# Moving a ScalarE copy behind the second gate, and convolving B and C in PSUM with tap-weighted projections

### Which function is being tuned?

```python
# x: (16, 512, 128) float32
xn = layernorm(x)
# s: a mixer block on xn
h0 = rmsnorm(xn, norm1_w)
z, xBC, dt_raw = split(h0 @ in_proj_w.T, [256, 544])       # 4 heads x 64, 16 states
xBC = silu(conv_b + sum(pad(xBC, 3)[:, k:k+512] * conv_w[:, k] for k in range(4)))
u, B, C = split(xBC, [256, 272]);  B, C = B/|B|, C/|C|
dt = softplus(dt_raw + dt_bias);  A = exp(A_log)
# a scan over 512 steps: S = 1/(1 + dt^2 A); w = S (w - dt A y + dt B u); y = y + dt w; o = y . C
o = (scan + D * u) * silu(z)
h = xn + o @ out_proj_w.T
s = h + (silu(rmsnorm(h, norm2_w) @ gate_w.T) * (rmsnorm(h, norm2_w) @ up_w.T)) @ down_w.T
# g: an int8 projection of xn with a scale per token, then silu
g = silu(quantised(xn) @ weight_q.T * scales + bias)
return x + s * g
```

### What was edited?

Two things. ScalarE's copy of the own query blocks (`place_own_queries`) moves, in the stages with both parts, from ahead of the gates to behind the second gate and the second half of the scaling of the quantised branch; in the first stage it stays where it was. And B and C are projected four times, with weights that hold the product of the projection and one tap of the convolution (`wbc`, built once at the start), over features shifted by that tap, accumulated in Y; VectorE's three taps and ScalarE's first one go, and SiLU reads Y with the bias. The projections now wait for both sequences' features at once, and the start loads one more tensor (64 KB) and has one more VectorE product.

```diff
@@ -80,6 +80,7 @@
 
 
         win = sb("win", [P, 2 * DI + 2 * NS])
+        wbc = sb("wbc", [P, TAPS, 2 * NS])
         wrep = sb("wrep", [P, HL])
         wgu = sb("wgu", [P, 2, NF])
         wo = sb("wo", [P, 2, P])
...
@@ -544,7 +545,7 @@
                     pe.wait_ge(ff_ready, 3 * k + 3 + b)
                     down(k, b)
 
-            pe.wait_ge(scaled_first, 2)
+            pe.wait_ge(scaled_first, 3)
             pe.wait_ge(act_set, 7)
             pe.wait_ge(pool_set, POOL_SET_FIRST)
 
...
@@ -564,12 +565,14 @@
                 if cur and has_n:
                     project_sequence(W1, win[:, P:DI], par, 1).then_inc(z_mm, 1)
                 if has_n:
-                    for j in range(4):
-                        b, t0 = divmod(BCW * j, SEQ)
-                        if t0 == 0:
-                            pe.wait_ge(xrT_ready, 2 * n + b + 1)
-                        i_ = mm(Y[32 * j:32 * j + 32, 0:BCW + TAPS - 1], win[:, 2 * DI:2 * DI + 2 * NS],
-                                xrT[:, nxt, b, t0:t0 + BCW + TAPS - 1], start=True, stop=True)
+                    for b in range(BP):
+                        pe.wait_ge(xrT_ready, 2 * n + b + 1)
+
+                    for i in range(TAPS):
+                        for j in range(4):
+                            b, t0 = divmod(BCW * j, SEQ)
+                            i_ = mm(Y[32 * j:32 * j + 32, 0:BCW], wbc[:, i, :], xrT[:, nxt, b, t0 + i:t0 + i + BCW],
+                                    start=(i == 0), stop=(i == TAPS - 1))
                     i_.then_inc(bc_mm, 1)
                     if cur:
                         pe.wait_ge(kc_in, DEC * (k + 1))
...
@@ -792,9 +795,7 @@
 
                     act.wait_ge(bc_mm, n + 1)
                     reused(act, bcn_ready, n)
-                    A(bc[:], Y[:, TAPS - 1:TAPS - 1 + BCW], ACT.Identity, bias=c(C_BCB), scale=c(C_BCW + TAPS - 1)).then_inc(bc_tap, 1)
-                    act.wait_ge(bc_conv, 3 * n + 3)
-                    A(bc[:], bc[:], ACT.Silu).then_inc(bc_silu, 1)
+                    A(bc[:], Y[:, 0:BCW], ACT.Silu, bias=c(C_BCB)).then_inc(bc_silu, 1)
                     act.wait_ge(bc_silu, n + 1)
                     A(bcs[:], bc[:], ACT.Square).then_inc(bc_sq, 1)
                     act.preload_act_table_set("natural_log_exp_and_others")
...
@@ -863,7 +864,6 @@
                     for b in range(BP):
                         evacuate_hnT(k, W0[:, SEQ * b:SEQ * b + SEQ], b)
                     last_tap(n, 1, nxt)
-                    place_own_queries(n)
                 act.preload_act_table_set("silu_and_others")
 
                 def gate(f):
...
@@ -887,6 +887,8 @@
                 if cur:
                     gate(1)
                     scale_quantised(k, par, 1)
+                if cur and has_n:
+                    place_own_queries(n)
                 if has_n:
                     if not cur:
                         act.wait_ge(z_mm, 2 * n + 1)
...
@@ -1032,6 +1034,9 @@
             dve.wait_ge(first_in, FIRST)
             V.tensor_scalar(win[:], win[:], c(C_N1), None, ALU.mult).then_inc(scaled_first, 1)
             rms_normalise(0, 0)
+            dve.wait_ge(scaled_first, 1)
+            V.tensor_tensor(wbc[:], wbc[:], win[:, 2 * DI:2 * DI + 2 * NS].unsqueeze(1).broadcast_to([P, TAPS, 2 * NS]),
+                            ALU.mult).then_inc(scaled_first, 1)
             V.tensor_scalar(wrep[:], wrep[:], c(C_N1), None, ALU.mult).then_inc(scaled_first, 1)
             V.tensor_copy(wq[:], wq8[:].bitcast(I8)).then_inc(act_set, 1)
             dve.wait_ge(act_set, 6)
...
@@ -1054,12 +1059,6 @@
                     token_stats(k + 2)
                 if has_n:
                     quantise(n, nxt)
-
-                    dve.wait_ge(bc_tap, n + 1)
-                    for i in range(TAPS - 1):
-                        if i:
-                            dve.wait_ge(bc_conv, 3 * n + i)
-                        V.scalar_tensor_tensor(bc[:], Y[:, i:i + BCW], c(C_BCW + i), bc[:], ALU.mult, ALU.add).then_inc(bc_conv, 1)
                     if not cur:
                         scale_later_weights()
                     dve.wait_ge(dt_mm, n + 1)
...
@@ -1234,9 +1233,11 @@
     rows[:, R_WS] = v["f_weight_scale"]
     rows[:, R_BIAS] = v["f_bias"]
 
+    taps_bc = np.ascontiguousarray(np.broadcast_to(cw[DI:].T, (P, TAPS, 2 * NS)))
+
     nc = bacc.Bacc("TRN2", target_bir_lowering=False, num_devices=1)
     arrays = {"x": v["a_x"], "w_in": w_in, "w_rep": w_rep, "w_gu": w_gu, "w_out": w_out, "w_down": w_down,
-              "w_q": w_q, "cols": cols, "rows": rows}
+              "w_q": w_q, "cols": cols, "rows": rows, "taps_bc": taps_bc}
     aps = [nc.dram_tensor(f"in_{k}", a.shape, mybir.dt.from_np(a.dtype), kind="ExternalInput").ap()
            for k, a in arrays.items()]
     out = nc.dram_tensor("out", v["a_x"].shape, F32, kind="ExternalOutput").ap()
```

More of the change, by code:

```diff
@@ L64, in reused, with build @@
         engine.wait_ge(sem, n)
-def build(nc, x, w_in, w_rep, w_gu, w_out, w_down, w_q, cols, rows, out):
+def build(nc, x, w_in, w_rep, w_gu, w_out, w_down, w_q, cols, rows, taps_bc, out):
     x_t = x.rearrange("b (c p) d -> (b c) p d", p=P)
@@ L171, in build @@
         (xrT_mm, xrT_ready, xqT_mm, xqT_ready, dt_mm, u_mm, bc_mm, ss_mm, z_mm, rep_mm, uT_mm,
-         u_tap, u_conv, u_ready, bc_tap, bc_conv, bc_silu, bc_sq, ss_guard, ss_ln, bcn_ready,
+         u_tap, u_conv, u_ready, bc_silu, bc_sq, ss_guard, ss_ln, bcn_ready,
          sz_ready, uT_ready) = sems(
             "xrT_mm xrT_ready xqT_mm xqT_ready dt_mm u_mm bc_mm ss_mm z_mm rep_mm uT_mm "
-            "u_tap u_conv u_ready bc_tap bc_conv bc_silu bc_sq ss_guard ss_ln bcn_ready "
+            "u_tap u_conv u_ready bc_silu bc_sq ss_guard ss_ln bcn_ready "
             "sz_ready uT_ready")
@@ L191, in build @@
         ident = row[:, R_ID, :]
-        first_loads = [(col[:], cols), (row[:, 0:R_SELB], rows[:, 0:R_SELB]), (win[:], w_in), (wrep[:], w_rep), (wq8[:], w_q)]
+        first_loads = [(col[:], cols), (row[:, 0:R_SELB], rows[:, 0:R_SELB]), (win[:], w_in), (wrep[:], w_rep), (wq8[:], w_q), (wbc[:], taps_bc)]
         later_loads = [(row[:, R_SELB:], rows[:, R_SELB:]), (wgu[:], w_gu), (wo[:], w_out), (wd[:], w_down)]
```

### Where does the old version spend its time?

The page is one execution under the profiler, slowest core; times in us unless marked ns, Lnnn a source line. Parts: engine busy times, 40 slices in busy tenths (PEclk is TensorE's granted clock), DMA queues, the critical chain, the costliest instruction groups (busy, mean ns, idle before and its releaser), DMA issues. The chain is left out here.

```text
span 589.5 us, 12031 instructions
## 1 busy us (share of the span) xinstructions
PE 449.1 (76%) x4784; PEld 291.8 (49%) x4784; DVE 434.3 (74%) x706; ACT 322.1 (55%) x585; POOL 194.6 (33%) x192
## 2 busy tenths in 40 slices
PE   0540888697869879697986978597886988688785
PEld 0210575265724566264743656255743657246654
DVE  6893789597886888678895878878894878824632
ACT  2763656556556566556546466565665475462251
POOL 5214310474024610355114730336103620243006
PEclk9965889897998979898898979989897979979989
DMA  6014001202031201212031110312011010301001
GB/s 185 1 36 112 3 2 41 74 18 56 2 78 37 73 2 29 56 31 73 3 67 45 43 33 1 76 37 72 2 43 36 19 54 3 78 1 54 22 0 36
DMA packets 34117, 24.05 MB, mean 41 GB/s; under 512 B 4624, under 2 KB 29456, under 8 KB 34064
## 3 DMA queue, kind: packets, MB, share of 16 engines
q1 hardware_dynamic: 34064, 23.28, 15.3%
HBM read 10.07 MB, written 4.19 MB: 24 GB/s over the span
## 5 line engine op out<-in xcount | busy, mean ns | idle before, releaser
L494 PE MATMUL W<-hnT,wgu 128*128 128x512 f32 (+1 forms) x192 | 104.5, 680 | 43.8 <-ACT sg L873 34.4
L494 PEld LDWEIGHTS W<-hnT,wgu 128*128 128x128 f32 (+1 forms) x192 | 35.3, 201 | 92.7 <-ACT sg L873 42.3
L359 POOL TENSOR_TENSOR ke<-kc,fac 128x1024 f32<-128x1024 f32 x8 | 15.4, 1928 | 190.0 <-DMA fac<-fx 190.0
L1051 DVE TENSOR_TENSOR ff<-sg,W 128x1024 f32<-128x1024 f32 (+1 forms) x23 | 28.0, 1217 | 56.2 <-ACT sg L873 53.8
L391 PE MATMUL W<-xrT,win 128*128 128x512 f32 x128 | 61.6, 605 | 2.7 <-DVE u L964 2.7
L459 PE MATMUL W<-gs,uT 128*64 128x128 f32 x512 | 42.7, 319 | 26.3 <-DVE dt L1075 14.5
L964 DVE SCALAR_TENSOR_TENSOR u<-W,col,u 128x1018 f32<-128x1018 f32 (+2 forms) x48 | 60.7, 1278 | 1.1
L459 PEld LDWEIGHTS W<-gs,uT 128*64 128x64 f32 x512 | 33.9, 161 | 32.0 <-issue 18.9
L369 POOL TENSOR_TENSOR g<-g,row 128x1024 f32<-128x1024 f32 x8 | 18.8, 2349 | 85.4 <-ACT g L757 85.4
L517 PE MATMUL W<-wd,ff 128*128 128x128 f32 (+1 forms) x384 | 44.4, 275 | 0.1
L517 PEld LDWEIGHTS W<-wd,ff 128*128 128x128 f32 (+1 forms) x384 | 43.7, 191 | 1.4 <-DVE ff L1170 1.0
(11 more groups left out here) (151 smaller groups left out, 993.6 us busy)
## 6 DMA issues: line engine op xcount, KB each, us to landing
xa<-in_x SPq DMA_DIRECT2D x8, 512.0 KB, 3.7
kc<-kx SPq DMA_DIRECT2D x32, 128.0 KB, 2.4
qd<-qx SPq DMA_DIRECT2D x32, 128.0 KB, 2.4
xf<-in_x SPq DMA_DIRECT2D x8, 512.0 KB, 3.9
out<-res SPq DMA_DIRECT2D x16, 256.0 KB, 2.3
fac<-fx SPq DMA_DIRECT2D x32, 19.0 KB, 1.9
row<-in_rows SPq DMA_DIRECT2D x1, 384.0 KB, 4.5
wgu<-in_w_gu SPq DMA_DIRECT2D x1, 352.0 KB, 4.9
```

The lines of the kernel that those rows point to most:

```text
L494: return mm(W[0:w, SEQ * b:SEQ * b + SEQ], wgu[:, which, P * f:P * f + w], hnT[:, SEQ * b:SEQ * b + SEQ], start=True, stop=True)
L1051: V.tensor_tensor(ff[0:w, f, :], sg[0:w, :], (W1, W0, W0)[f][0:w, :], ALU.mult).then_inc(ff_ready, 1)
```

### How fast was the old version?

| | |
|---|---|
| time, median of 3 (lowest to highest) | 593.26 us (590.98 to 593.83) |
| profiled execution: time, span | 591.29 us, 589.5 us |
| TensorE busy: matmul, weight load | 449.1 us (76%), 291.8 us (49%) |
| VectorE, ScalarE, GpSimd busy | 434.3 us (74%), 322.1 us (55%), 194.6 us (33%) |
| mean granted TensorE clock | 0.906 |

### What happened to the run time?

Faster: a run takes 1.6% less time than it did.

The kernel after takes 582.85 us (median of 4, 581.75 to 584.55) against 593.07 us; the ratio is 0.9836, 95% interval 0.9801 to 0.9871. It is faster by 10 us, where 28 were forecast.

A forecast was written before the change was run, and what follows sets the result against it. TensorE's wait for the first gate was taken to bound each stage's second half; 5.2 us gained less 1.0 us lost gives 4.2 us in seven stages, 29 us, less 1 at the start: 593.3 - 28 = 565 us, 8 in 10 between 554 and 577.

The forecast's parts named there:

- The first gate waits for the copy, the copy waits for a transfer: Middle stage: ScalarE stands 4.50 us for the query transfer, copies 1.06 us, starts the first gate at 380.82; TensorE waits 4.53 us.
- the copy costs nothing behind the second gate: ScalarE, each stage with both parts: the moved 1.06 us copy falls behind the second gate, where ScalarE waits anyway.
- That makes 5.2 us in each of seven stages: Gates and up projection: 4 to 4.5 us of TensorE's wait and most of 1.03 us of slow matmuls go.
- the convolution of u as VectorE's next bound: Middle stage: once the gate is early, VectorE's convolution of u, ending at 379.15, releases the second gate's projection near 380.
- The size of the gain itself: Stages with both parts: about 5.2 us gained in each by the earlier gates, before the B/C cost.
- the slow matmuls behind the wait: TensorE, middle stage: four matmuls after the gate wait take 3.01 us instead of 1.98; most of that 1.03 us goes.
- B and C cost 1.0 us a stage: B/C projection grows from 0.64 to 1.7 to 2.6 us, delaying dt projections and scores; 1.0 us lost per stage.
- About 1 us lost at the start: Start of the kernel: about 1 us was subtracted from the 29 us gain.
- The way to slower, accumulating matmuls that no longer overlap: B/C projection: thirty-two matmuls one after another take 12.8 us, 12 us more in eight stages, about 655 us; slower chance 0.05.

### Why was the prediction wrong?

The kernel became faster by 10 us, from 593.07 to 582.85 us, where 28 us were forecast. **The main cause:** the gates came forward as forecast, but they pulled VectorE's normalisation of the next pair and GpSimd's products for queries and quantised branch into the same microseconds, and the normalisation then took 45.2 us over six stages instead of 12.8. With GpSimd made to wait until the normalisation is over, and nothing else changed, the kernel took 541.45 us.

- *The first gate waits for the copy, the copy waits for a transfer.* Right. After the change the gate starts 3.8 us behind the start of the convolution of u instead of 9.4, and TensorE's 4.5 us wait there is gone. Moving the copy alone gives all of the change's gain: 580.56 us. That the copy costs nothing behind the second gate held in the kernel after, where ScalarE stands idle right behind it (4.29 us in a middle stage); with GpSimd made to wait, ScalarE has no idle time between the copy and the third gate, and what the copy costs there was not tried.
- *That makes 5.2 us in each of seven stages.* This step failed. It named the convolution of u as VectorE's next bound and went no further: what VectorE does between that and the second gate's product was taken at its old length, and what GpSimd would be doing then was not asked. Before, the normalisation ran in 2.14 us, in a gap between GpSimd's products. After, it took 5.8 to 9.2 us a stage, stood in front of the second gate's product, and TensorE waited 5.1 us in one middle stage for that product instead of 4.5 us for the gate. The stretch from the convolution of u to the down projection became 1.6 us longer over the six stages that normalise and 7.9 us shorter in the seventh, which does not. The kernel before already had the sign: the product behind the normalisation (xr) took 3.30 us there beside GpSimd's weighting of the quantised branch, and 1.22 us at its shortest.

Busy time of the normalisation by stage, before and after (columns: window, its length, busy time and count, granted clock, DMA share, GB/s):

```profile
80.00:144.00 64.00, 2.14 (x8) 0.94 0.17 44
144.00:209.00 65.00, 2.14 (x8) 0.95 0.17 43
...
sum 448.00, DVE 12.82; mean DVE 1.83
```

```profile
80.00:144.00 64.00, 8.05 (x8) 0.95 0.17 43
144.00:209.00 65.00, 5.79 (x8) 0.95 0.17 43
...
sum 448.00, DVE 45.15; mean DVE 6.45
```

- *The size of the gain itself.* Too small. Without the meeting the stretch from the convolution of u to the down projection falls from 24.2 us (mean of seven) to 17.5, so 6.6 us a stage, not 5.2. The term that was mis-sized is the slow matmuls behind the wait: one group of four was counted, 1.03 us a stage, while all gate and up matmuls fell from 104.5 to 90.7 us, 2.0 us a stage. In one middle stage TensorE's idle time in that stretch fell from 5.95 to 1.42 us, the 4.5 us that were forecast, and its busy time from 17.84 to 16.00 us, at a granted clock of 1.00 instead of 0.93.
- *B and C cost 1.0 us a stage.* Wrong, in the other direction. The projections overlap as estimated (1.93 us for four taps, 1.7 to 2.6 expected), and VectorE does wait longer for the scores (1.14 us instead of 0.32 in a middle stage), but no time is lost by it. Alone, the convolution in PSUM leaves the time where it was (591.68 us, ratio 0.9993, 0.9974 to 1.0012); with the meeting out of the way it gives 7 us (548.79 us without it, 541.45 us with it). Where these 7 us come from is not shown: TensorE waits 4.6 us less for dt but 3.8 us more for another product of VectorE, and its mean granted clock is higher (0.937 to 0.951 against 0.914 to 0.927).
- *About 1 us lost at the start.* Right, as far as the trace shows it: VectorE's first convolution of u begins at 25.79 us instead of 24.88.
- *The way to slower, accumulating matmuls that no longer overlap,* did not come about: 32 records of 379 ns each fit into 1.93 us.
- Neither DMA nor the clock nor the start of the gates explains the long normalisation: in the kernel before, with only extra GpSimd products laid beside it, it went from 2.14 to between 5.82 and 5.89 us a stage, and in the first stage of the table the granted clock (0.94 and 0.95) and the DMA share (0.17) are alike with 2.14 and with 8.05 us.

### What carries over to other kernels?

When a wait is removed, list what every engine will then be doing at the same time, not only what waits next: an operation that ran in another engine's gap may lose it, and its old duration with it. If a group of instructions on VectorE has become longer with the same shape and count, look at GpSimd's rows in that window, and let the engine that has slack wait for the one on the path. A wait that is worth nothing in one schedule (592.34 us, ratio 0.9997) can be worth 41 us in the next.

### What did the runs show of the hardware?

VectorE's f32 normalisation (128x128, SBUF to SBUF, a tensor-scalar operation) takes 332 ns at its shortest, 337 ns in the median of the kernel after, and up to 2499 ns beside GpSimd products that take 2346 ns. In the kernel after, its last instruction in one stage starts 0.07 us ahead of the GpSimd product of 382.91 to 385.25 and ends just behind it:

```profile
382.84 2.50 DVE L930 TENSOR_SCALAR xn<-xa,mv,st 128x128 f32<-128x128 f32 x1
```

Against shorter products, of 0.80 us, its instructions take 0.73 us on average. The xr product, with two inputs from SBUF, took 3.30 us in the kernel before, where a GpSimd product of 2.35 us had started just ahead of it, and 1.22 us with GpSimd made to wait:

```profile
389.74 2.35 POOL L369 TENSOR_TENSOR g<-g,row 128x1024 f32<-128x1024 f32 x1 [7.23 <-ACT g L757]
389.87 3.30 DVE L935 TENSOR_TENSOR xr<-xn,st 128x1024 f32<-128x1024 f32 x1
```

VectorE's operations with an input from PSUM did not change: six instructions of the convolution of u take 7.72 us with GpSimd's products beside them, and the product of gate and up 1.21 to 1.22 us in every case.

The Trainium skill, "SBUF — State Buffer", section "Who interferes with whom", describes one pair of ports that VectorE and GpSimd share. A VectorE operation in a two-port mode, which tensor-scalar operations can enter, contends for the pair, and whoever issues first holds it for the whole instruction while the other stands still. An operation with two SBUF inputs contends with GpSimd's reads, and one with at most one SBUF input outside the two-port modes does not contend. The runs agree: a 0.33 us instruction lasts up to 2.50 us beside a product of 2.34 us, the xr product 3.30 us instead of 1.22, and operations with a PSUM input are spared. That the normalisation runs in such a mode, and that it is this port, was not tested apart from the meeting itself.
